# A new order of the parts on all five engines of an eight-layer kernel

## The edit

Only the five strings of ORDER change. Each keeps exactly the letters that it had, so every operation, operand, buffer and semaphore is the old one, and the PSUM banks are numbered anew from TensorE's order. The strings hold 1901 parts for TensorE, 2225 for VectorE, 1575 for ScalarE, 697 for GpSimd and 398 for SyncE (the DMA queue). On TensorE 562 parts keep their place and a part moves 2.2 places in the mean; on ScalarE 563 and 1.4, on VectorE 272 and 5.7, on GpSimd 123 and 2.8, on SyncE 98 and 2.3. The largest moves of VectorE are layer-norm statistics: those of stage 1 (1.lnA) come 40 places earlier in the mean, those of stage 2 (2.lnA) 32; five of the largest moves are of letters without instructions.

The start of TensorE, VectorE and SyncE, in letters and then in steps (stage.step#part), and TensorE's string around the first expert tile:

```diff
 ORDER = {
     "T": (
-        "eeabaababaacadbdcdbadfdZagdbdgehhhghdcigdfhhhhdgbigdhjhhhgdkcigafdhhehhgdbigdahhhjhdkcgfadghihhdbhdgihgehhdgchjgdfkh"
+        "eeabaabcbdadacdbadbafdagdbdgehdghhhcgidfhhhhdgbigdhjhhhgdkcagifdehhhhgdbigdahhhjhdkcgifdZgahhhdghbdgiehhhhgdcgijfdh"
...
     "V": (
-        "yaay((hybabaabcabacbbacbaabdaeeceedeeceebaeeeeeeceedeebbeeffeecegedaeebefe(feeceedgeeeefceefebedeegaaeeffceeaeedbbgb"
+        "ahbabaaabbcbcaaacbbadaeeceedebeceebeea(eeeeceedabeefeaefeecegebdeefaeefeecebgedfieeeebaeecfeedja(eeifegfeceedeeibgej"
...
     "S": (
-        "cccccabccaacaaeeeeeedggdfdddgddddddgdddddgddfddddgdddddddfddddddddddfdddddfddddffddddddddddddddfddjiiiiiiiiiiiiihhhi"
+        "aaccaccabccccaeeeeeeddgdddgddgdgddddddfdffdfdddgdddddgddddddddddddddfddddddddddddfdfddddddfdddddddjiiiiiiiiihhiiiihi"
...
```

More of the change, by code:

```diff
@@ L75 @@
     "T": (
-        "eeabaababaacadbdcdbadfdZagdbdgehhhghdcigdfhhhhdgbigdhjhhhgdkcigafdhhehhgdbigdahhhjhdkcgfadghihhdbhdgihgehhdgchjgdfkh"
-        "hhhgdiibedghhacjgdhhkgfidhhhhegdbgdiahhghcgdhjhhhhfkdieigdbahgjdhkgdchghfdhhhheidgbagihhhdghjcgdkhhhhfdiiegdbghhjhdg"
-        "kcgdhlhhhhfiiegdbjdgkhhgdhhcgdilhhhhedfmigdbjdgkhgdhhhcgifdhhhhlgdiehgdhjchgdhkgdfhhhhdgeiidghhcjgdhhkgdfhhhhdgeiidg"
-        "hhcjdghhkdghfidhhhgdighhdjgnkhhfhhgogmhhooigienhjghhhkhghhophlmiionpjokpmpoolnqppmooppooowppnqplowpoomqpplnoowppmoop"
@@ L80 @@
[L80 to L91, removed]
@@ L92 @@
-        "54859247373+4553898348784+45545598879+88+9+9+"),
-    "V": (
-        "yaay((hybabaabcabacbbacbaabdaeeceedeeceebaeeeeeeceedeebbeeffeecegedaeebefe(feeceedgeeeefceefebedeegaaeeffceeaeedbbgb"
[L95 to L113, removed]
@@ L114 @@
-    "A": (
[L115 to L128, removed]
@@ L129 @@
-    "G": (
[L130 to L135, removed]
+        "eeababaabcdbadacdbadafdagdbdgehdghhhcgidfhhhhdgbigdhjhhhgdkcagifdehhhhgdbigdahhhjhdkcgifdZgahhhdghbdgiehhhhgdcgijfdh"
@@ new lines @@
+        "hhhkdgibedghhacjgdhhkgfdiehhhhdgbgdhhiaghcgdhjhhhhfkdieigdabhgjdhkgdchghfdhhhheidgbgdiahhhhgjcdgkhhhhfdiiedgbgdjhhhg"
+        "kcgdhlhhhhfieidgbjdghkhgdhhcgdlihhhhdefimdgbjdghkgdhhhcgifdhhhhlgdiehhgdjchgdhkgdfhhhhdgeiidghhcjdghhkgdfhhhhdegiidg"
+        "hhcjdghhkdgfihdhhhgdighhdhjgnkghfoghhhhmoogiienjhghhhhkghopilhhmionjpokpmponloqpmpoopponwolpqpwopomopolpopnqwopmoppo"
+        "wpnoqwopolopwopmqpolnwropmolnpmopqplopnopopqmrpooploopnopmpqoxolpopnopxqprmpopnoloqmppooopnlpoopqpopmoonplopqxopmoxp"
@@ new lines @@
+        "onpxrpoqpoppwosqpoptooxpposotspqtpsstsptupsqxtutssuurtxtsvvvrvstsustsusyutvtvszvutCsvuutsvtssttusyuuvzvvCttuuAvtusvr"
+        "stvusrtvAsstyuBvutuvzuBtsvrsCsttsvrsuvtvusuytvutuzvssutstAusCvtvuvuytBvsstuuzvrvAuBtyvsstyvuzutssvCutzvCtsvtyuzsvruA"
+        "sstAuvtCutyvzsBvvtruusAtvBsytCuzvsruvBvsutsAtutCvyszvAsrstuutvBtBvuststvCsuuytCszvAuuvvusBttvuytrvzusvCvtAssuystAtuv"
+        "zuItBvBuvAuBvAuvCJBvyuzuIvCvAIBJCJIKKyIzJJKIIKCJJAKDKKEBEFEEFFGEFGEHFHGEFFHEGEGFHEHFGGEFHEHFGEGFEHHFEGGFHEHFGEGFHEHE"
@@ new lines @@
+        "GFGHFEFGHEFHEGEGFHHFGEGFHEHFGGFEHHEFEGGFHHEFGEGFHHEFGGFHEHEGFGHEFHGFGEHEHFGGFEHEHGGFHHFGGHHIIJJIIKIJKIJKJLIJLMJKKMKL"
+        "IIJLMJKNKOPNMPQONRQKSSSSTTPONLRMUPVSSSSQTORQTSSLNUMSSRLTTOMUPVSLSLNTVQPMSSRTONSSSSQPOMUTRLTQSSVNSSRLTTOPUNVSPUQSSSMT"
+        "OMRLTQVSSSSMTUTRLLSONVMZSUPSSNTOQPMLTLRVNSSSSQPNOTMTURQVSSPSSNTORTUMSSSSPOQTWTWRQUSSVNSSRTZONPWXTSSSSPOQXVQRTUTXWXSS"
+        "WYWXWXSSRTWXZXUYYVXXSSSSXTUTYWXWYTVXVXUXVXWYUXWXVYXYXWXWXYXXXYXWXYYWXXY01X6026XYX6Y2Y6616106621---132321301221342135"
@@ new lines @@
+        "2415340125413251323414523051243145524113Z-5-42354321-543701523212432134548351354125714Z23283245301452475235848114553"
+        "1924+35401258317923482251341+534214553988741321+3425241595310+3485124278104571332425195+1302243213584182342154335045"
+        "587892314+3521142459534+53288437141221034525192138351048234153+142545273541925388714123+43250134251753984+5123282148"
+        "45728957433+45359883784845454558+9789+88+9+9+"),
+    "V": (
+        "ahbabaaabbcbcaaacbbadaeeceedebeceebeea(eeeeceedabeefeaefeecegebdeefaeefeecebgedfieeeebaeecfeedja(eeifegfeceedeeibgej"
+        "efeecefebdeebg(eeffeeceeieedigeeeefcfejeideegeeffeeceegdeeffeeeeceegdeeejfjfeieeieeceedfgeeeefeedeegeeeyeffeedeegeee"
+        "effeedeejgeefeeeefeiegklmnffopqpkglqmpnffqoprqrpgkqrlrjpmqnkpiyqopsyqrrplqrpjqrmpnqkrrpoqjzpsqlrprqmttnrpkqopqrsjprq"
+        "lprqmuniprqpoiqtkpsrrlqtmjprqpniqirporqjuisktlmjipqrprqnkpoqprqlprqursprqmpjkqpnrrqoprqpslmrqnkproqusprqpjljrtqrpqmn"
+        "porqpsqprkrlrqmpnqklpqsrporqprqmprqpnroqrkpsqpqlrmrnrpqkpqlsrpoqpmrqrnpqpqposrqrupkrtrlqpmqnposqpqrprrqrvrpqvpwwqsxv"
+        "uxpwxqrrrtvutwvxwxsvvwIxJwxtvvKIywJyAxvywBxKwvIwxxvvCwxywvyxAJyvDwxwvGxwyBvxKywvCxGvyIuywDAEwuxyvyBxvwxvwxJwyExyvKFw"
+        "vIywCFxxAJvvGwKuxwyxyvIvDtBwxAwtyytvxvwxCyvywxuwvxtABEwxvvJwGxKvDyyuwyyFxvACwBEyyFxvwBDwxvyxwyvAxCyyBwGCvxGvDywCuuwx"
+        "DExvyEvyyAwBGwxCtyFxvvwyxDEwAvFBxtGwuxyvCyywyvyFxvwAEBDxGvyywCExwxvvwxFvwDyAFxvwuBxvGwyxwGyyvxCvwxywEDFyAvBwxyyxvCvw"
+        "xGwyAxBEvDwDEvxyvwxCyFwFDvEyFxwyxyAyEGFBCyDGEyOAFGBOPOCPOOPDGEPPOOHFMLPMLNMPNLMMLNMLNMNLLMZNMNMLLZNMNLMLZNMNMLLNMNLL"
+        "MNMLNMNLLMNMNLLMNNMLLMNNMLMLZNMNMLLNMNLLMNMNLLNMMNLMLNMNLLMNNMLLNNMLLMNNOQORQSOPROSQPORQPTSRUQOPSTQPORUPVOTPPUVWOWWW"
+        "RTWUWVWWPVSXXWWWWQQRTQUYWWWSWQXVXRSQRTSRUXXTRWSYWVWUWXSYWWWWTVXQQSUQQWWWWTXUXVRYQ0R0RXVXWWWWSSY0WWWRWTSXUTRYXUVSTXX6"
+        "YUV6T1WWWWUXSWWWWVTX10YVWWUWXWT6YXVWWWW0UXX6TWW1WWUXV10XY6VX026W1WWW3X0WWWW324Y2XX114315234334012404X3Y32103352443X4"
+        "455X301X5Y12Y0343Y422434310530Y447773412354132853423408331244533844524375433592475+4734847-343554*-59*/+9-8/9+/=+-/9"
+        "=<*8+-/>*<9=-+9-<*>/+7=87>/*9=9<-+</*>+9=-/>-*<+9/>=9+<*-(/)(=+>9<*=/9-[*>+/(+=<]<-/>9*=->9+/8(<(+*-)9>[=]<*9(-=>/+<"
+        "*((=/+-><*=9/>*<97+-=->*/7-<(+9=()(/+>=*<[9-]<*=/>+8/{9*=<(9>+-(/>*+)<-=[-]/{(>9<*-(=7}*>(<=9!+/-*$>()=(<+-/[(]*9>9+"
+        "{<{/}>=!+9/+-<%*=$(->8*98/()+[({(<=]>=/-<*{9>}8-<*+-9(=>/9+<!7%*/>=$+*9-(7)=/<[+<>]{{}9>/7(!=-%*9+=</*$<-+>9-/(*>(=8"
+        "<9+>/=*%{<(+)(9/->*[(+-]{}/9!=+$-9<*=/-+><7*9%(/=9->+*<=/-+*=<>(-/9)><+{*[]{(9(-/>=}*9+=!<-*>(</=$(<(+*/)>{[]{-=(}>9"
+        "<%=!>+/<(-$8*9>-9*=+/*<%+8>()=-/[<]((*>{{}9=9+-/!-$+<=9*/-<>9+/+*=-/{9=>(<+*<>*-9/{=}(>(+)9=%<!(/(>*9+-<$=>*</-+/(9="
+        "*-+>)[]<{*{8/9>-(}=%+9=/-+*<!/=<>9*(-$+<=9>[/*(]+><%(){/9=-[-*]+>/{*9-}{<!+$>{}(-(=!/=*<$<(>()=[(*%><]({>=({}<!>${{}"
+        "()![]%${{}%!${{}!%$%%"),
@@ new lines @@
+    "A": (
+        "ddaiabacabaacaaebffaffffgcffebgdffffhgffcfafebgffdfafhgcffeffbffgaffdgffcffhbegffdffachffgfbfegffdffaffcffhggbedffah"
+        "ffffcffbgedffgffaffhcffggbeffdffhffcffgjgebfdfhffffgcffjgdbekffhffffgcffebgjffdffhcffgffebgffdffchffgffebgffdffchffg"
+        "ffegffffhfflffefgfmkmgmfdflhffngffnjgmknhlnmmknljmmnnknmmnsnljnmmnsmnmmknmljnnmsnmknsmmlnnmsmmjnmsnknnjmlsmonkmjmnln"
+        "knmnmmlnnmjnmokmnmjnmlnnkmmtmnjmntlnnokmmnnljmnmmknmmnnmjnlmmnkmnlnjmntmnmkntlmnntmnmsnnmmpnmnmmtnpmnmqqpnqppnorppqq"
+        "trqqpptporrqqprpoqpuprqprqqrprvrqpqpqpqrurqprpqrvprrqpqooqrppuqrrpqpvroqpprqrqproqrppuqrpqqrpqvrqpqrrurpqpropvurqrqu"
+        "pqrpqrpppvuqrqrovprvpqquprrqoqrppqrurrvoppqrqprpvqupqoqrprqpqrpqpqrupvprrqqrrpquorrqvpqpvqpruqpqrvrrqArrurrAvBABABuA"
+        "BBvAABBwwxxxwxwyxwywzxwzxywxzyyxwwzxyzyxwzxwzwyxyzxzwyxywxzwzwyxyzxwyxwzywxyzwxxzzyywwxwzzyxywxzwyyzxwxzwzyxywzxzwyy"
+        "wxxwzzyyzxxzywyzxwzywyxzwxzwyyxzzyywxyzzyzzAABBAABABABCADCBBADCABCDBEFEDGFEHHHHIIGFECHHHHJDIIGFHHGHCEJHIIDCHHHHFJCDI"
+        "CEGIDHHHFHEIIGFJDHHCHGIHEIHCHHHFJEJGIIDFDCHHHHGIIJCHCHDHFEHJIDIEGFCCHHHHEIGIDEFJHHHHIGDIEFHHJHHIIDFGKLKLHHJGIHHEIHHH"
+        "HFEKMIIFGMNLNGHJHHHKMKIMKLNMNKMNLINHHHHKMJNMLNMMLIIMNNJKNMKMNLMJMNLMLNKJNMKNNMLNMMKMLLNMNKMNLMNMMKNLNMNMNKMPLONNMNUO"
+        "NUMNMNUQUQUUPUUOPPRYYYRPQRSSQPOQPRSQRTSPQPSTPRQOTPSQRPTSRQPRSTPQSRQTROSTPTPRQSTRPQYSYPQTRSQTSPRYQRTVOSPQSPRQRTSRPTST"
+        "QWRPQSPTSVQRSQTRWPRTQSTPOQTVSRRQSWWTPPTXQPRTSQOTPRSQRWXSVWPQRTSRPQPSTTSQPTRSXQWRWVPPTRSQTSRPQTXQPSORTSWPQQTWPRVRTVOP"
+        "TSQXPSRRQPOSRQTSPQSWRTWQRPRTSPTQSQTOSWWVRXPRTQSSTPTRXQPTQSRSQWRWTVPRTPQOSPTRSQPXQRPWSSOPQWRTTRPQSSTPQTRSTVXPRQSWWQRP"
+        "TVPQRSRTSQOPTSRQPVXWTSPRQSQWPTQWTWRRVXTVRSSQTSRWXWSTTVWTWTVWXWWWXXX"),
@@ new lines @@
+    "G": (
+        "eaaaacadcaacdabcaadcdcaabdcfadcbdcbbafbdcabafdcdcdbcbbdcfffbbbdcfdbdbcbfdfgffigfgfgffgfhghhghhglhjhhhglhhhjhhkhhhkjg"
+        "lhhhhlhhhjhhgghhhjhhhhhkjlghjhkjhlhhkkghhjhhhkgjhhjkhhhhkjghhhhhkhjhhkjhhhhkhhjkkjkqkmmmnmnoomnmonppopnpmnmmommnpomo"
+        "nmnpnnopmmmopporonnnnopponporproprropprrrrrrrrrsssrrstvsuvtsuwvtwstwvwtxuyvtwxtuywxvuywvtxtuywvxuwtvyxtvsywutxuwvxyz"
+        "wttyuwvuxvwyxtvytxuszwuytvxuywvtwxyuxvwytuxvtvyuvwxtuzwtuyxxwvyuwtuyxvtyzvwuvxxuywvysttwuuvxzyxvwtysuwxyttxvswuytzuw"
+        "vxywxvtuyxtwvyuxwytsvtuzxywxvyutwvuxwtvyxwutyxuvytwxztvyuvwuwtvtxywvutwxtuyvusvwxuyxtzyxvwtvuywxvuystuwxzwyvuxytxxyv"
+        "wuytvtwxuyzxwvyuttvuwvxtwxtwyuvutvyxwuuxytvywxtywxvzuutwsyvtxwyvuxwvyuttwvxutwuyxvzwyxutwzxvytvtyuxvwyuvxuywzxuyxyxy"
```

(8 more changed lines are left out.)

## The computation

```python
# x: (16, 128, 256) f32, ctx: (16, 128, 128)
x = x + L0_xattn(layernorm(x), ctx, pos)    # 32 heads of 8, axial rope, softmax
x = x + L0_ffn(layernorm(x))                # product keys: top 8 of 128 x 128, 4 heads, e_down / e_up
x = x + L1_xattn(layernorm(x), ctx, mask)   # 16 heads of 128, 8 for k and v, masked softmax
x = x + L1_ffn(layernorm(x))                # 7 routed experts (top 2) and one shared expert
x = x + L2_xattn(layernorm(x), ctx)         # 16 heads of 16, normed q and k, two softmaxes (112 and 16 keys)
x = x + L2_ffn(layernorm(x))                # ternary weights, silu(h1) * h3
x = x + L3_xattn(layernorm(x), ctx)         # 16 heads of 128, rms-normed q and k
x = x + L3_ffn(layernorm(x))                # 32-wide fp8 blocks, silu(gate) * up
```

## The kernel as it stood

| | |
|---|---|
| timed runs, median (lowest to highest of 3) | 1971.29 us (1968.14 to 1973.09) |
| span of the profiled execution | 1967.4 us |
| busy: TensorE / VectorE / ScalarE / GpSimd | 1890.1 / 1641.0 / 1259.5 / 769.4 us |
| weight loads of TensorE (overlap its matmuls) | 1505.5 us |

### Profiler output for the unedited kernel

How to read it: one execution, slowest core, us unless ns; L and a number is a source line. 1 busy time by engine, 2 the same in 40 slices (tenths; PEclk the granted TensorE clock), 3 DMA queues, 4 the chain that set the end, 5 groups by cost and what they waited for, 6 DMA issues and landing times. The chain is left out here.

```text
span 1967.4 us, 44931 instructions
## 1 busy us (share of the span) xinstructions
PE 1890.1 (96%) x15558; PEld 1505.5 (77%) x15558; DVE 1641.0 (83%) x4453; ACT 1259.5 (64%) x3210; POOL 769.4 (39%) x1122
## 2 busy tenths in 40 slices
PE   5999999999999999999799899999999999999998
PEld 3777899989988888888699777897565666566666
DVE  6888899998978998886755689886889998988897
ACT  3878888788865455554465566865676656656652
POOL 6443021000011223222102887513877666666540
PEclk8999999999999999999899999999999999999999
DMA  9500210000034433434222001016776455555540
GB/s 328 183 2 3 92 45 2 2 2 2 2 113 132 151 120 129 161 117 135 78 87 68 28 28 55 2 61 212 239 229 219 152 166 161 186 170 169 182 145 27
DMA packets 227290, 215.82 MB, mean 110 GB/s; under 512 B 25934, under 2 KB 202984, under 8 KB 226040
## 3 DMA queue, kind: packets, MB, share of 16 engines
q1 hardware_dynamic: 202648, 134.28, 22.5%
q0 software_dynamic: 24416, 78.66, 11.1%
HBM read 115.85 MB, written 96.99 MB: 108 GB/s over the span
## 5 line engine op out<-in xcount | busy, mean ns | idle before, releaser
L2465 POOL TENSOR_SCALAR sm<-sm 128x1 f32<-128x1 f32 x128 | 34.8, 272 | 506.1 <-DVE sm L1752 505.3
L1519 ACT ACTIVATE areaB<-i128h,workB 128x128 f16<-128x128 f16 x512 | 156.4, 393 | 0.5
L1680 ACT ACTIVATE workA<-pb,workA 128x128 f32<-128x128 f32 x256 | 113.8, 458 | 26.2 <-DVE workA L2346 25.4
L1093 PE MATMUL pb<-areaB 128*128 128x128 f32 x1024 | 124.9, 279 | 0.5 <-ACT workB L1509 0.5
L1137 PEld LDWEIGHTS pb<-xT,areaA 128*128 128x128 f32 x1024 | 119.1, 192 | 5.8 <-issue 5.1
L1093 PEld LDWEIGHTS pb<-areaB 128*128 128x128 f32 x1024 | 119.5, 194 | 2.2 <-ACT workB L1509 0.9
L1137 PE MATMUL pb<-xT,areaA 128*128 128x128 f32 x1024 | 121.0, 275 | 0.0
L1471 ACT ACTIVATE areaA<-pb 128x512 f32<-128x512 f32 x192 | 105.2, 604 | 21.9 <-PE pb L1011 21.1
L1327 PE MATMUL pb<-areaA,workA 128*128 128x256 f32 x512 | 118.6, 379 | 0.0
L1160 PE MATMUL pb<-areaA,workA 128*128 128x256 f32 x512 | 117.2, 380 | 0.0
L1327 PEld LDWEIGHTS pb<-areaA,workA 128*128 128x128 f32 x512 | 96.1, 190 | 26.4 <-issue 15.0
(11 more groups left out here) (424 smaller groups left out, 5620.5 us busy)
## 6 DMA issues: line engine op xcount, KB each, us to landing
turn<-workA POOLq DMA_DIRECT2D x64, 256.0 KB, 2.5
workA<-turn SPq DMA_DIRECT2D x256, 64.0 KB, 2.1
turn3q<-workA POOLq DMA_DIRECT2D x64, 256.0 KB, 2.8
turn3k<-areaA POOLq DMA_DIRECT2D x64, 256.0 KB, 2.9
workB<-turn3q SPq DMA_DIRECT2D x256, 64.0 KB, 2.3
workA<-turn3k SPq DMA_DIRECT2D x256, 64.0 KB, 2.2
turn3p<-areaA POOLq DMA_DIRECT2D x64, 256.0 KB, 2.7
rows_in<-areaB SPq DMA_DIRECT2D x7, 2048.0 KB, 16.1
```

The lines of the kernel that those rows point to most:

```text
L1093: m = eng.matmul(p[:, e * 128:(e + 1) * 128], w.ed[:, k, (4 * c + e) * 128:(4 * c + e + 1) * 128], xT[:, k, :], start=(k == 0), stop=(k == 1))
L1519: m = eng.activation(u.far[:, g], i128h[:, :], ACT.Square, bias=u.at[b % 2][:, 8 * c + g:8 * c + g + 1])
L1680: m = eng.activation(u.P[i][:, h], p[:, h * 128:(h + 1) * 128], ACT.Exp, accum_out=u.den[i][:, h:h + 1], bias=u.nb[i][:, h:h + 1], scale=u ...
```

## On the chip

New time over old: 1.0141, so slower.

The new order takes 2000.70 us (median of four runs, 1999.55 to 2004.11) against 1971.16 us before: a ratio of 1.0141, 95% interval 1.0122 to 1.0159, so 29.5 us slower. The profiled execution, the slowest of the four, spans 2002.3 us against 1967.4.

The account below looks back on a forecast made before the run. TensorE, busy 1890.1 of 1967 us, was taken as the bound, with only 77 us idle able to move. Gains of 3, 1 to 2 and 1 us, less about 1, made 5: 1971 less 5 is 1966 us, range 1946 to 1988.

Parts of the forecast that it names:

- TensorE sets the time, its busy time stays, and only 77 us of idle time can move.: Whole kernel: TensorE is busy 1890.1 of 1967 us, no operation is added or removed, so only idle time can change.
- The early gains: Expected savings in TensorE's idle time: 3 us at the start, 1 to 2 us in attention waits, 1 us for expert rows.
- the start: Beginning of the kernel: earlier transposes of q and k and first score part start the softmax chain sooner, saving 3 us.
- the wait for the first expert rows: TensorE's 9.9 us wait until the first expert rows return from memory: looked fixed, might shrink by 1 us.
- the small waits: TensorE's waits for VectorE in the attention stages, such as 3.1 us for its maxima: 1 to 2 us saved.
- one more part of the shared expert inside the wait: Expert-row wait: the new order keeps 9.dn#4 behind the last ranking part, work of under 1 us inside that wait.
- New waits elsewhere should give back about 1 us.: Rest of the kernel, no place named: new waits would cost about 1 us of the gains.
- the three windows that the prediction looked at: TensorE's idle time: 21.9 us in the first 100 us, 12.5 between 900 and 1000, 7.8 between 1100 and 1200.
- The way to the other side: Engines in strict order: unready parts block those behind, costing 17 us, about 1984 us; chance of slower 0.28.
- the 35 us of thinly spread idle time: TensorE's idle time outside the three listed windows, some 35 us; growth by half would cost 17 us.

## Afterwards

### Why the prediction was wrong

The prediction was 1966 us, 5 us faster; the kernel takes 2000.7 us, 29.5 us slower, outside the range that ended at 1988 us.

**The main cause.** The new order of the last two stages no longer hides the trips of q, k and p (queries, keys and softmax values of the last attention) through device memory, and TensorE waits. With the new order kept only up to about 1320 us and the old one from there on, the kernel took 1963.75 us; with the old one first and the new one from there on, 2004.94 us. With the three trips left out under both orders, the new order took 1946.56 us and the old one 1953.99 us: the loss of 29.5 us became a lead of 7.4 us. TensorE's wait for p's return rose from 3.0 to 15.8 us, VectorE's behind the write of k from 7.8 to 20.0 us.

The transfers land as fast as before (medians of 2.1 us for p's reads, 2.7 to 2.8 us for its writes); what is late lies around them. The traces give it as means over the 64 parts of each step. p's trip, from the end of VectorE's transpose to the landing of the last piece, is no longer: 8.9 us in place of 9.0. But VectorE starts that transpose 13.9 us after TensorE has finished the scores, in place of 12.1. q's trip is longer, 11.8 us in place of 9.9, mostly because GpSimd issues its write 2.8 us after the transpose in place of 1.5. k's trip takes 12.6 us in place of 12.3. The two kernels with half of each order agree with the kernel whose end they have within 0.2 us in each of these. So p is made later, ahead of its trip, and q waits longer for its turn at GpSimd. That the trips are needed for the loss is shown; what delays p's transpose is not.

**TensorE sets the time, its busy time stays, and only 77 us of idle time can move.** TensorE did stay the engine to read, but the premise bounded the gain, not the loss: idle time rose to 103.4 us, and busy time rose as well, by 8.5 us. Three of the five windows between 1400 and 1900 us were granted 0.97 or 0.98 of the clock in place of 1.00, but that is not the whole of it: with the old order first and the new one from 1332 us on, the mean granted clock was 0.991 as before, and TensorE was still busy for 1899.9 us in place of 1890.1.

**The early gains.** The prediction put 3 us on the start, 1 us on the wait for the first expert rows and 1 to 2 us on the small waits. The new order up to 1320 us alone gained 8.0 us, so the sign was right, but the terms were not. The first 100 us hold 20.2 us of idle time in place of 21.9, a gain of 1.7 us where 3 were put. The wait for the expert rows fell from 9.9 to 5.8 us, four times what was put on it, and not for the reason given, one more part of the shared expert inside the wait: a conversion of 128x8 values on VectorE, in the chain that leads to the rows, took 0.17 us in place of 4.84 once GpSimd no longer cleared buffers beside it. No term foresaw that, so this gain was luck. Between 1000 and 1100 us 4.5 us were lost again.

**"New waits elsewhere should give back about 1 us."** This is the step that failed. It was a figure without a row behind it, and it measured 37 us, all of it from the order of the last two stages: 2000.70 us with the new order to the end, less 1963.75 with the old order from about 1320 us on. The idle time outside the three windows that the prediction looked at (the first 100 us, 900 to 1000 and 1100 to 1200 us) grew from 34.8 us (76.9 less 42.1) to 64.9 us. The trace before had what was needed to see the risk: between 1500 and 1900 us TensorE was 97 to 100% busy behind a chain over four engines and two transfers, with waits of only 3 us for p. Such a stage is not safe because it is full. It is full because the order hides the chain, and an order that hides it less well has little to win there and much to lose.

**The way to the other side.** As the strongest rival the prediction named parts that aren't ready and block what stands behind them, on VectorE, with the 35 us of thinly spread idle time growing by half, to 1984 us; it gave slower a chance of 0.28. The kind was right, and VectorE has a share in it, as p's later transpose shows. But it takes the trips through GpSimd and SyncE to make it a loss, and the thin idle time nearly doubled (34.8 to 64.9 us). Counted in the strings, the scores and their product with the values are no closer on TensorE than before (18.2 parts apart in the mean, 17.8 before), so counting parts on TensorE would not have shown it.

On a wait at a queue's head, the Trainium skill, page "PSUM — Partial Sum Buffer", section "Engine vs sequencer instructions", says that the queues of ScalarE, VectorE and GpSimd are strictly first in, first out; the trace agrees, with 20.0 us in which VectorE stood idle ahead of its transposes of k. The Trainium skill, page "DMA: Bandwidth & Descriptors", section "Anatomy of one DMA — SWDGE (gpsimd) path", says that a wait on a semaphore happens on the issuing sequencer and not in the DMA engines; the trace agrees for the writes of p, which land a median of 2.8 us after GpSimd issues them, though GpSimd waits 45.8 us in all for their data from 1350 us on.

**What stays open.** k's trip was not left out by itself, and the transfer's time, the single buffers, the turn in the queues and GpSimd's issuing were taken away only together. Whether one engine's order does the harm wasn't tried, and neither was what makes VectorE's transposes of p start later.

### What to carry to other kernels

When all engines' orders change at once, read the change stage by stage, and ask of each full stage what keeps it full: a stage that hides a chain over several engines and transfers has little to win from another order and much to lose. Here TensorE's idle time between 1400 and 1900 us was 9.5 us, and the new order made it 33.3. A hybrid of the two orders, cut at one moment of a trace, tells in two runs which half to keep; here the new first part with the old end took 1963.75 us against 1971.76 for the old order. When a wait for a transfer grows and its time to landing doesn't, follow the data link by link, from what makes it to what uses it: here p was made 1.8 us later, and q's write stood 1.3 us longer ahead of its issue on GpSimd. The wait total of the queue that reads it back can mislead: SyncE's for p's write went from 118.4 to 205.2 us when q's trip was left out, and the kernel became 24.7 us faster.

### What the runs showed of the hardware that was not expected

The trips of q, k and p share no buffer, only the queues of GpSimd and SyncE, and yet leaving out q's alone shortened TensorE's wait for p from 15.8 to 10.3 us, and leaving out one trip gave back 25 or 38 us where all three gave 54.

VectorE's conversion of 128x8 values takes 0.17 us, and it took 4.84 us in the three traces in which GpSimd cleared buffers at that moment: those of the old order, of the old order without the three trips, and of the old order up to 1332 us with the new one behind it. Each time it ended within 0.1 us of the last clearing. In the new order the clearing met another conversion of that size, which took 2.17 us and ended with it too, while a search for maxima just before ran beside it in 0.17 us. Why the conversions wait was not tested.

TensorE's busy time for the same matmuls is not fixed: 1890.1 us before, 1898.6 in the new order, 1899.9 with the new end behind the old first part, and 1888.8 with the old end behind the new first part. The granted clock is part of it at most, as the kernel with 1899.9 us and the one before had the same mean, 0.991; the rest stays open.
